# A four-layer gated cross-attention and mixture-of-experts kernel: the last experts with units on partitions, down products that give tokens, identity products in TensorE's waits, new order tables

## The chip, the cores and the metric

The kernel runs on the 8 cores of one Trainium2 chip. Each core takes an eighth of the batch (8 sequences of 64 tokens, width 128) with all the weights, and the cores do not talk to each other. The metric is device microseconds of the slowest core.

## The reference, cut to what matters

Four layers, each a gated cross-attention and then a gated mixture of experts, all in float32:

```
for l in 0..3:
    x = x + tanh(g_xattn[l]) * xattn_l(layernorm(x), ctx)
    x = x + tanh(g_ffn[l])   * ffn_l(layernorm(x))
```

The first three expert layers are `silu(y @ gate) * (y @ up) @ down` summed over experts with routing factors (top 6 of 32, top 2 of 8, top 2 of 8) and a shared expert. The last one, which the change rewrites, has 4 experts of 256 units with a layernorm of their hidden units:

```
h_norm = layer_norm(h, rn_g, rn_b)
g = softmax(h_norm @ router_w.T); top2_w, top2_idx = top_k(g, 2); top2_w /= sum(top2_w) + 1e-8
hid = relu(layer_norm(einsum('bsd,edh->bseh', h, w1), ln_g, ln_b))
expert_out = einsum('bseh,ehd->bsed', hid, w2)
return layer_norm(sum of the two chosen experts * top2_w, on_g, on_b)
```

## The kernel before, in words

A core's 512 tokens are 4 tiles of 128, in two groups g of two tiles (256 tokens). The phases are A0, F0, A1, F1, A2, F2, A3, F3 (A attention, F experts), each run for g = 0 and g = 1, so `F2.1` is the third expert layer for the second group. While one group is in its experts, the other is in an attention.

Each phase is written as small generator programs, one an engine (`frontF0.0`: norm turned, router, routing; `upF0.0`: gate and up products; `downF0.0`: down products; `gateF0.0`: silu on ScalarE and VectorE; `scaleF0.0`: routing factors on POOL; `norm...`: layernorms). `in_turn` weaves the programs of an engine into one instruction stream by a table written out by hand (`TENSOR_ORDER`, `SCALAR_ORDER`, `VECTOR_ORDER`, `POOL_ORDER`): each word runs one program on to its next `yield`. Each engine runs its own stream strictly in order, with waits on semaphores between the engines.

Expert chunks: F0 has 17, F1 18, F2 9, a group each. A chunk is 128 hidden units. L1598 and L1599 are its gate and up products (weights stationary, the 256 tokens of `yT` moving), L1658 the tanh on ScalarE, L1697 and L1704 two VectorE operations that give `prod` (units on partitions, 128 x 256), L1687 POOL's multiplication by the routing factor, L1615 the down product, accumulated in one bank over the chunks:

```
nc.tensor.matmul(d_bank[:, 0:GC], weight(K, p, j, 2), V.prod[...], start=j == 0, stop=j == J - 1)
```

Its result has features on partitions. So at the end of the phase ScalarE copies it, scaled by the gate (L1661), TensorE turns its two tiles (L1620), and VectorE adds it to X (L1709), which releases the next layernorm (`x_done`).

The last experts (F3) in the kernel before: tokens are on partitions. `up(i)` makes the 1024 hidden units of tile i (L1923), ScalarE squares them with a sum for each expert (L1990), VectorE makes the variance, POOL its power of -1/2 (L640, the `power` helper of all norms), VectorE scales them to z (L2040), TensorE turns z in 16 transposes (L1967), ScalarE applies gain, bias and relu (L2008), TensorE makes the down products (L1978, `hid` stationary), VectorE mixes the experts (L2053), and the norm of the result follows. The mean of each token's units is removed by centring w1 once (`prepare`, VectorE). `route_second` is 13 small VectorE operations from L1820 on. Thirty products of the identity with itself (L1929) stand in `F3.1`, ten ahead of its first transposes and twenty after its up products; nothing reads them.

Loads are issued by SyncE in one fixed order. PSUM has 8 banks: 0, 1 and 3 for up products, 2 (D_BANK) for down, 3 (R_BANK) for routing, 4 to 7 for attention. L730, L740 and L996 are products of keys and values (`keysA0` to `keysA2`), L786 is POOL's spreading of keys for A0 and A1, L806 A0's and A1's scores, L847 their queries.

## Time and profile before

| | us |
|---|---|
| median of 3 runs | 285.81 (285.28 to 285.96) |
| the profiled execution | 284.04 |
| its span on the slowest core | 282.3 (all cores 278.8 to 282.3) |
| TensorE busy in it | 242.6 |
| VectorE busy in it | 201.0 |
| ScalarE / POOL busy in it | 113.1 / 109.1 |

The span runs from the first to the last instruction; the run's time is 1.7 us longer. PE is TensorE's matmuls, PEld its weight loads, DVE VectorE, ACT ScalarE, POOL GpSimd. A float32 product is two instructions, a transpose one. The duration of a matmul includes its latency, so a run of them takes less than their sum.

### The profile page before, as it was taken

The page shows a single profiled execution, that of the slowest core. Times are in us where ns is not written, and L with a number is a line of the kernel's source. Part 1 is how long each engine was busy: PE and PEld are TensorE (multiplying, and loading weights), DVE is VectorE, ACT ScalarE, POOL GpSimd, SP SyncE. Part 2 cuts the span into 40 slices and gives each one's busy share as a digit, 9 for nine tenths or more (in the row PEclk, how much of TensorE's full clock was granted, in tenths as well). Part 3 has the DMA queues.
Part 4 walks back from the last instruction along what each step waited for, and adds up shares of the span by engine and source line. Part 5 has one row for each costly group of instructions (what it writes and reads, how often), then busy time and mean ns, then how long its engine had stood idle before and what let it go on. Part 6 is the DMA issues. An engine that isn't in the chain of part 4 may idle for free.

```text
span 282.3 us, 5049 instructions; the slowest of 8 cores (278.8 to 282.3 us)
## 1 busy us (share of the span) xinstructions
PE 242.6 (86%) x1802; PEld 184.8 (65%) x1802; DVE 201.0 (71%) x654; ACT 113.1 (40%) x265; POOL 109.1 (39%) x163
## 2 busy tenths in 40 slices
PE   0698878999998999799999999999489996887972
PEld 0345664788857888488887787788346763755761
DVE  7609659989987768767888897666556777695274
ACT  2265744543225413335234441544245527540450
POOL 3258035059238840074502663702226245013201
PEclk9999999999999999999999999999979999798898
DMA  5993000299538000691005000000000000000000
GB/s 133 248 363 132 3 0 0 70 227 293 222 99 201 4 0 1 180 330 44 0 1 151 3 0 0 0 2 2 0 2 2 0 1 2 1 0 21 0 0 19
DMA packets 6088, 19.47 MB, mean 69 GB/s; under 512 B 1600, under 2 KB 2544, under 8 KB 5680
## 3 DMA queue, kind: packets, MB, share of 16 engines
q1 hardware_dynamic: 6064, 19.16, 23.1%
q8 instruction: 14, 0.23, 0.3%
q14 instruction: 10, 0.08, 0.1%
HBM read 18.81 MB, written 0.34 MB: 68 GB/s over the span
## 4 chain that ended last, share of the span: by engine, by line
PE 52%; DVE 16%; issue 11%; DMA 8%; POOL 6%; ACT 4%; SPq 1%; POOLq 0%; DVEq 0%
PE ps L1615 11%; PE ps L1598 8%; PE ps L1599 7%; DMA work<-c_scratch 4%; DMA rows<-in_rows 2%; DVE expert_yt L623 2%; PE ps L1923 2%; PE ps L665 2%; PE ps L1978 2%; DVE work L1704 2%; POOL work L1687 2%; PE ps L823 1%; POOL attn L786 1%; PE ps L814 1%; DVE work L1697 1%
## 5 line engine op out<-in xcount | busy, mean ns | idle before, releaser
L1687 POOL TENSOR_TENSOR work<-work 128x256 f32<-128x256 f32 x64 | 46.3, 742 | 42.3 <-DMA work<-c_scratch 24.9
L1658 ACT ACTIVATE work<-ps 128x256 f32<-128x256 f32 x88 | 32.8, 383 | 46.3 <-PE ps L1599 46.2
L1697 DVE SCALAR_TENSOR_TENSOR work<-work,ps 128x256 f32<-128x256 f32 x88 | 36.4, 414 | 19.1 <-ACT work L1658 18.8
L1615 PE MATMUL ps<-work,raw 128*128 128x256 f32 x176 | 46.0, 385 | 2.1 <-POOL work L1687 2.1
L1598 PE MATMUL ps<-yT_expert,raw 128*128 128x256 f32 x144 | 44.9, 393 | 0.6 <-ACT vd L1237 0.5
L1599 PE MATMUL ps<-yT_expert,raw 128*128 128x256 f32 x144 | 43.3, 383 | 0.0
L1704 DVE SCALAR_TENSOR_TENSOR work<-work,ps 128x256 f32<-128x256 f32 x88 | 36.6, 416 | 1.7
L1615 PEld LDWEIGHTS ps<-work,raw 128*128 128x128 f32 x176 | 31.4, 190 | 7.3 <-POOL work L1687 2.7
L1599 PEld LDWEIGHTS ps<-yT_expert,raw 128*128 128x128 f32 x144 | 27.7, 192 | 3.8
L1598 PEld LDWEIGHTS ps<-yT_expert,raw 128*128 128x128 f32 x144 | 24.7, 191 | 6.3 <-DVE work L1704 2.4
L786 POOL TENSOR_TENSOR attn<-kT,diag 128x512 f32<-128x512 f32 x16 | 16.3, 1042 | 19.4 <-PE ps L806 14.5
L640 POOL TENSOR_TENSOR raw<-raw,minus_half 128x4 f32<-128x4 f32 (+2 forms) x7 | 7.2, 1021 | 33.5 <-DVE raw L2088 22.1
L640 POOL TENSOR_TENSOR expert_rstd<-expert_rstd,minus_half 128x2 f32<-128x2 f32 x10 | 7.0, 704 | 27.7 <-DVE expert_rstd L617 27.1
L1679 POOL TENSOR_TENSOR work<-yT_expert,work 128x256 f32<-128x256 f32 x16 | 11.9, 757 | 14.5 <-ACT work L1648 13.4
L929 DVE TENSOR_REDUCE attn<-ps 128x16 f32<-128x1024 f32 x8 | 9.8, 1219 | 9.1 <-PE ps L806 9.1
L640 POOL TENSOR_TENSOR attention_rstd<-attention_rstd,minus_half 128x2 f32<-128x2 f32 x8 | 5.8, 722 | 20.2 <-DVE attention_rstd L617 20.1
L881 ACT ACTIVATE attn<-attn 128x1024 f32<-128x1024 f32 x8 | 8.4, 1056 | 9.8 <-DVE attn L941 5.3
L2008 ACT ACTIVATE raw<-ps,cols 128x256 f32<-128x256 f32 x16 | 8.4, 560 | 9.5 <-PE ps L1967 9.2
L886 ACT ACTIVATE attn<-ps 128x1024 f32<-128x1024 f32 x8 | 8.2, 1025 | 9.6 <-PE ps L814 9.6
L814 PE MATMUL ps<-ident,attn 128*128 128x128 f32 x64 | 8.6, 277 | 2.1 <-ACT attn L881 2.1
L1967 PE MATMUL ps<-ident,raw 128*128 128x128 f32 x32 | 6.4, 313 | 4.4 <-DVE raw L2040 3.9
L1598 PE MATMUL ps<-work,raw 128*128 128x256 f32 x32 | 9.9, 391 | 0.2
(239 smaller groups left out, 452.7 us busy)
## 6 DMA issues: line engine op xcount, KB each, us to landing
work<-c_scratch SPq DMA_DIRECT2D x16, 256.0 KB, 6.2
raw<-in_experts SPq DMA_DIRECT2D x3, 1152.0 KB, 14.2
raw<-in_experts SPq DMA_DIRECT2D x4, 768.0 KB, 10.7
work<-c_scratch SPq DMA_DIRECT2D x4, 512.0 KB, 6.2
raw<-in_experts SPq DMA_DIRECT2D x2, 960.0 KB, 13.8
w_x<-in_w_x SPq DMA_DIRECT2D x1, 896.0 KB, 16.5
...
```

What stands on the lines that cost most here:

```text
L640: pool.tensor_tensor(out, source, K.minus_half[:, 0:source.shape[1]], ALU.pow).then_inc(ready, 1)
L786: last = pool.tensor_tensor(V.kbd[i][:, y, :, :], K.kT[p][:, t, y, :].unsqueeze(1).to_broadcast([P, HP, SEQ]), K.diag[:, :].unsqueeze(2).t ...
L814: last = nc.tensor.transpose(bank[PT_SMALL[i][j // 4]][:, (j % 4) * P:(j % 4 + 1) * P], pr[:, j * P:(j + 1) * P], K.ident[:, :])
L929: dve.tensor_reduce(mx, scores_of(i), axis=AX.X, op=ALU.max).then_inc(steps.sem, steps.one())
L1598: mm(bank[:, 0:GC], weight(K, p, j, 0), moving, start=True, stop=True)
L1599: mm(bank[:, GC:2 * GC], weight(K, p, j, 1), moving, start=True, stop=True).then_inc(K.gu_psum.sem, 1)
L1615: nc.tensor.matmul(d_bank[:, 0:GC], weight(K, p, j, 2), V.prod[chunk_number(p, g, j) % PRODS], start=j == 0, stop=j == J - 1).then_inc(K.d ...
L1658: act.activation(V.th[n % 3], K.bank[up_bank(p, g, j)][:, 0:GC], ACT.Tanh, scale=0.5).then_inc(K.th_ready.sem, 1)
L1679: pool.tensor_tensor(V.yc[r % YCS], yT[:, :], V.c[:, r, :], ALU.mult).then_inc(K.yc_made.sem, 1)
L1687: pool.tensor_tensor(prod, prod, V.c[:, r, :], ALU.mult).then_inc(K.hid_made.sem, 1)
L1697: dve.scalar_tensor_tensor(out=V.gate[n % 2], in0=V.th[n % 3], scalar=1.0, in1=bank[:, 0:GC], op0=ALU.add, op1=ALU.mult).then_inc(K.gate_m ...
L1704: dve.scalar_tensor_tensor(out=V.prod[n % PRODS], in0=V.gate[n % 2], scalar=0.5, in1=bank[:, GC:2 * GC], op0=ALU.mult, op1=ALU.mult).then_ ...
```

## The change

1. *Down products give tokens.* In F0, F1 and F2 each down product of 256 tokens becomes two, with 128 tokens of `prod` as the stationary operand and the down weights (128 columns) moving. The bank then holds tokens on partitions: ScalarE's copy and the two transposes at the end go, and the gate's factor moves into VectorE's addition.
2. *The last experts with units on partitions.* The variance of expert e's units of token y is y' G y with G = w1 w1' / 256 (128 x 128, `gram`). TensorE makes G y for all four experts (`quadratic`), VectorE multiplies by y with a sum. With r = (variance + eps) ** -1/2 > 0, relu(g r h + b) = r relu(g h + b / r): the gain g is folded into w1, b / r enters as a product of K = 32 (`shifted`: b on one row of each of four row groups, 1 / r turned to rows in `rootT`), and r goes into the mixing factors. z, its transposes and the squares go; relu is two operations of 128 x 512 on ScalarE and two on VectorE a group.
3. *Preparing it.* `gram` (TensorE, ScalarE) and `gain` (POOL) run once, ordered in among F2.0 and A2.1: eight transposes of w1, eight products for G, two transposes for b, eight transposes back after the gain. F2.1's routing transposes and its wait now stand behind `w3_scaled`.
4. *Identity products.* `IDLE` gives, for programs in the order of their places, how many products of the identity with itself are issued there; L1929's thirty go.
5. *Four new order tables.* One stretch is shown (`gram`, and the down products of F2.0 together at the end of A2.1).

```diff
+IDLE = {
+    "keysA0": (3, 1, 2, 1, 2, 3, 2, 0,),
+    "A0.0": (1, 3, 0,),
+    "A0.1": (0, 3, 2,),
+    "A2.0": (0, 0, 3, 0,),
+    "A3.0": (0, 3, 2, 1, 1, 0,),
+    "A3.1": (0, 0, 3, 1, 3, 1,),
+    "frontF2.1": (1, 1, 1,),
+    "upF0.0": (3, 1, 3,),
+    "upF1.1": (1, 0, 0,),
+    "upF2.0": (0, 1, 0, 0, 0, 0, 1, 0, 0,),
+    "F3.0": (0, 0, 0, 0, 0, 1, 0, 0, 0, 0,),
+    "F3.1": (2, 3, 0, 0, 0, 0, 0, 0,),
+}
...
+upF2.0 A2.1 upF2.0*3 A2.1*2 frontF2.0 A2.1 upF2.0 A2.1 upF2.0 gram*4 A2.1*2 upF2.0 gram upF2.0 gram upF2.0 A2.1 gram
+upF2.0 gram upF2.0 A2.1*2 upF2.0 A2.1 upF2.0 A2.1 gram upF2.0 A2.1*2 downF2.0*2 A2.1 downF2.0 A3.0 downF2.0*6
...
+def idle_products(nc, K, program):
+
+    counts = iter(IDLE.get(program, ()))
+
+    def products(bank):
+        for _ in range(next(counts, 0)):
+            nc.tensor.matmul(bank[:, 0:P], K.ident[:, :], K.ident[:, :], start=True, stop=True)
+
+    return products
...
-        nc.tensor.matmul(d_bank[:, 0:GC], weight(K, p, j, 2), V.prod[chunk_number(p, g, j) % PRODS],
-                         start=j == 0, stop=j == J - 1).then_inc(K.down_done.sem, 1)
-    yield
-    pe.wait_ge(K.dt_ready.sem, K.dt_ready.value(p, g, 1))
-    for i in range(TG):
-        last = nc.tensor.transpose(d_bank[:, i * P:(i + 1) * P], V.dt[:, i * P:(i + 1) * P], K.ident[:, :])
-    last.then_inc(K.outT_psum.sem, 1)
+        prod = V.prod[chunk_number(p, g, j) % PRODS]
+        for i in range(TG):
+            last = nc.tensor.matmul(d_bank[:, i * D:(i + 1) * D], prod[:, i * P:(i + 1) * P], weight(K, p, j, 2),
+                                    start=j == 0 and i == 0, stop=j == J - 1 and i == TG - 1)
...
-    act.activation(V.dt, K.bank[D_BANK][:, 0:GC], ACT.Copy, scale=K.gates[:, 4 + p // 2:5 + p // 2])\
...
+    dve.wait_ge(K.down_done.sem, K.down_done.value(p, g, J))
     x = K.X[:, own(g), :].rearrange("p t d -> p (t d)")
-    dve.tensor_tensor(x, K.bank[D_BANK][:, 0:GC], x, ALU.add).then_inc(L.x_done.sem, 1)
+    dve.scalar_tensor_tensor(out=x, in0=K.bank[D_BANK][:, 0:GC], scalar=K.gates[:, 4 + p // 2:5 + p // 2], in1=x,
+                             op0=ALU.mult, op1=ALU.add).then_inc(L.x_done.sem, 1)
...
+TURN3, QUAD3, ROOT3 = (R_BANK, CC), ((0, 1), (CA, CB)), (R_BANK, CD)
+HID3_ORDER = ((2, 0, 1, 3), (0, 1, 2, 3))
...
+    for x in range(2):
+        yield
+        if x == 0:
+            pe.wait_ge(K.w3_steps, CENTRED)
+            pe.wait_ge(K.c_ready.sem, K.c_ready.ended(F2, 0))
+        else:
+            pe.wait_ge(K.w3T_ready, x)
+        for i in range(4):
+            q = 4 * x + i
+            last = nc.tensor.transpose(bank[:, i * P:(i + 1) * P], K.w1[:, q // 2, q % 2 * P:(q % 2 + 1) * P], K.ident[:, :])
+        last.then_inc(K.w3T_psum, 1)
+    yield
+    pe.wait_ge(K.w3T_ready, 2)
+    for q in range(Q3):
+        last = nc.tensor.matmul(bank[:, q // 2 * P:(q // 2 + 1) * P], K.w1T[:, q, :], K.w1T[:, q, :], start=q % 2 == 0,
+                                stop=q % 2 == 1)
+    last.then_inc(K.gram_psum, 1)
+    yield
+    pe.wait_ge(K.gram_ready, 1)
+    pe.wait_ge(K.w3_steps, W3_PREPARED)
+    for c in range(2):
+        last = nc.tensor.transpose(bank[:, c * P:(c + 1) * P], K.shift_cols[:, c, :, :].rearrange("p e k -> p (e k)"),
+                                   K.ident[:, :])
+    last.then_inc(K.shift3_psum, 1)
+    for x in range(2):
+        yield
+        if x == 0:
+            pe.wait_ge(K.w3T_scaled, 1)
+            pe.wait_ge(K.shift3_ready, 1)
+        else:
+            pe.wait_ge(K.w3_scaled, x)
+        for i in range(4):
+            last = nc.tensor.transpose(bank[:, i * P:(i + 1) * P], K.w1T[:, 4 * x + i, :], K.ident[:, :])
+        last.then_inc(K.w3_psum, 1)
+
+
+def l3_gram_scalar(nc, act, K):
+
...
+    pool.wait_ge(K.gram_psum, 1)
+    pool.tensor_tensor(K.w1T, K.w1T, K.ln3_g.unsqueeze(2).to_broadcast([P, Q3, P]), ALU.mult).then_inc(K.w3T_scaled, 1)
...
+    def quadratic(i):
+        mm(bank[QUAD3[g][i]], yT[:, i * P:(i + 1) * P], K.gram[:, :], start=True, stop=True).then_inc(K.quad_psum.sem, 1)
+
+    def up(e):
+        for c in range(2):
+            mm(bank[e][:, c * GC:(c + 1) * GC], K.w1[:, e, c * P:(c + 1) * P], yT[:, :], start=c == 0, stop=False)
+
+    def shifted(experts):
+        for c in range(2):
+            for e in experts:
+                last = mm(bank[e][:, c * GC:(c + 1) * GC], K.shift3[32 * e:32 * e + 32, c * P:(c + 1) * P],
+                          V.rootT[g][32 * e:32 * e + 32, :], start=False, stop=c == 1, tile_position=(32 * e, 0))
+                if c:
+                    last.then_inc(K.hid_psum.sem, 1)
+
+    idle = idle_products(nc, K, stage_name(p, g))
     if g == 0:
...
+    pe.wait_ge(K.root_made.sem, K.root_made.value(p, g, TG))
...
+        last = nc.tensor.transpose(root_bank[:, i * P:(i + 1) * P], K.root[:, g, i, :, :].rearrange("p e k -> p (e k)"),
+                                   K.ident[:, :])
...
+        ready = (K.hid_scalar, K.hid_vector)[n % 2]
+        pe.wait_ge(ready.sem, ready.value(p, g, n // 2 + 1))
+        for i in range(TG):
+            for c in range(2):
+                last = mm(bank[e][:, i * D:(i + 1) * D], V.hid[n][:, c, i * P:(i + 1) * P], K.w2[:, 2 * e + c, :],
+                          start=c == 0, stop=c == 1)
+        last.then_inc(K.down_done.sem, 1)
...
+        dve.wait_ge(K.quad_psum.sem, K.quad_psum.value(p, g, i + 1))
+        for e in range(E3):
+            last = dve.scalar_tensor_tensor(out=V.product[:, i, e, :], in0=K.bank[QUAD3[g][i]][:, e * D:(e + 1) * D],
+                                            scalar=1.0, in1=L.yt[:, i, :], op0=ALU.mult, op1=ALU.mult,
+                                            accum_out=V.quad[:, g, i, e:e + 1])
+        last.then_inc(K.var_steps.sem, 1)
+
+    def guarded(i):
+        dve.wait_ge(K.var_steps.sem, K.var_steps.value(p, g, 2 * i + 1))
+        dve.tensor_scalar(V.var[:, g, i, :], V.quad[:, g, i, :], 0.0, EPS, ALU.max, ALU.add).then_inc(K.var_steps.sem, 1)
...
+        dve.tensor_tensor(K.root[:, g, i, :, 0], V.var[:, g, i, :], V.rinv[:, g, i, :], ALU.mult).then_inc(K.root_made.sem, 1)
...
+        dve.tensor_scalar(V.hid[n], K.bank[HID3_ORDER[g][n]].rearrange("p (c t) -> p c t", c=2), 0.0, None, ALU.max)\
...
+    dve.tensor_tensor(V.cw[g][:, :, 0:E3], V.cw[g][:, :, 0:E3], V.rinv[:, g, :, :], ALU.mult).then_inc(K.mix_scaled.sem, 1)
```

## Rows read from the trace of the kernel before

**Rows 1.** The page: its head, and part 1 (busy time, share, instructions).

```profile
span 282.3 us, 5049 instructions; the slowest of 8 cores (278.8 to 282.3 us)
...
PE 242.6 (86%) x1802; PEld 184.8 (65%) x1802; DVE 201.0 (71%) x654; ACT 113.1 (40%) x265; POOL 109.1 (39%) x163
```

**Rows 2.** Table of stretches, whole span: length; busy us of each engine; granted clock; DMA.

```profile
50.00:177.00 127.00, 122.22 (x901) 98.63 (x902) 102.15 (x312) 46.32 (x106) 57.02 (x78) 1.00 0.35 101
177.00:200.00 23.00, 22.18 (x234) 18.20 (x234) 14.10 (x36) 10.75 (x23) 7.14 (x10) 1.00 0.01 1
200.00:204.60 4.60, 1.16 (x8) 0.89 (x8) 3.20 (x16) 0.38 (x1) 1.61 (x3) 1.00 0.00 0
204.60:208.20 3.60, 3.60 (x12) 2.51 (x11) 1.97 (x15) 1.05 (x3) 0.52 (x1) 0.53 0.01 2
...
242.00:245.20 3.20, 3.19 (x17) 2.96 (x16) 1.64 (x14) 2.15 (x6) 0.00 (x0) 0.54 0.00 0
...
259.00:262.70 3.70, 3.70 (x8) 1.64 (x8) 0.68 (x4) 0.00 (x0) 0.42 (x1) 0.54 0.02 4
```

**Rows 3.** The chain that ended last, 60 to 80 and 226 to 236: start, us, what.

```profile
70.47 4.32 PE ps L1615 x20
...
229.49 0.48 ACT work L1661
...
230.02 0.45 PE ps L1620 x2
...
230.50 0.43 DVE X L1709
```

**Rows 4.** Groups by form, whole run: busy us, mean ns, idle before.

```profile
L1687 POOL TENSOR_TENSOR work<-work 128x256 f32<-128x256 f32 x64 | 46.3, 742 | 42.3 <-DMA work<-c_scratch 24.9 <-DVE work L1704 17.2
L1615 PE MATMUL ps<-work,raw 128*128 128x256 f32 x176 | 46.0, 385 | 2.1 <-POOL work L1687 2.1
...
L1615 PEld LDWEIGHTS ps<-work,raw 128*128 128x128 f32 x176 | 31.4, 190 | 7.3 <-POOL work L1687 2.7 <-issue 1.0
...
L1168 DVE TENSOR_TENSOR attn<-ps,attn 128x512 f32<-128x512 f32 x4 | 2.8, 690 | 0.1
...
L1138 ACT ACTIVATE attn<-ps 128x512 f32<-128x512 f32 x4 | 2.4, 598 | 2.0 <-PE ps L1036 2.0
```

**Rows 5.** Timeline of the start: start, us, engine, line; in brackets the wait before.

```profile
11.15 2.04 PE L730 MATMUL ps<-cT_first,w_first_c 128*128 128x512 f32 x2 [1.76 <-ACT cT_first L753]
...
14.00 4.05 POOL L786 TENSOR_TENSOR attn<-kT,diag 128x512 f32<-128x512 f32 x4 [4.89 <-ACT kT L757]
...
17.37 2.74 PE L996 MATMUL ps<-ctxT,w_c 128*128 128x512 f32 x6
...
20.04 1.09 PE L806 MATMUL ps<-attn 64*64 64x512 f32 x8
```

**Rows 6.** Timeline beside A3.1.

```profile
240.71 0.66 PE L1967 MATMUL ps<-ident,raw 128*128 128x128 f32 x4 [2.69 <-DVE raw L2040]
```

**Rows 7.** Timeline of F3.1.

```profile
258.20 0.38 ACT L678 ACTIVATE yT_expert<-ps 128x256 f32<-128x256 f32 x1 [4.11 <-PE ps L665]
...
259.10 5.38 PE L1923 MATMUL ps<-raw,yT_expert 128*128 128x512 f32 x8
...
264.31 4.63 PE L1929 MATMUL ps<-ident 128*128 128x128 f32 x40
...
264.56 1.01 POOL L640 TENSOR_TENSOR raw<-raw,minus_half 128x4 f32<-128x4 f32 x1 [5.15 <-DVE raw L2034]
...
270.04 0.16 DVE L1820 TENSOR_REDUCE route<-route 128x2 f32<-128x16 f32 x1
...
272.43 0.18 DVE L1827 SCALAR_TENSOR_TENSOR raw<-route 128x16 f32<-128x16 f32 x1
...
273.33 1.06 PE L1978 MATMUL ps<-raw 128*128 128x128 f32 x8
...
276.91 0.61 DVE L2053 SCALAR_TENSOR_TENSOR raw<-ps,raw 128x128 f32<-128x128 f32 x2 [0.55 <-PE ps L1978]
```

More of the change, by code:

```diff
@@ L714, in small_context_tensor @@
     if p == A0:
+        idle = idle_products(nc, K, "keysA0")
+        for n in range(6):
+            yield
+            pe.wait_ge(K.const_steps, 3)
+            idle(K.bank[3])
         yield
@@ L720, in small_context_tensor @@
         last.then_inc(K.cT_psum, 1)
+        for n in range(2):
+            yield
+            idle(K.bank[3])
         yield
@@ L834, in project @@
             .then_inc(K.proj_psum.sem, 1)
+    idle = idle_products(nc, K, stage_name(p, g))
+    for n in range(2):
+        yield
+        pe.wait_ge(K.const_steps, 3)
+        attention_banks_free(pe, K, p, g)
+        idle(bank[CC])
     yield
@@ L1078, in project @@
         last.then_inc(K.proj_psum.sem, 1)
+    idle = idle_products(nc, K, stage_name(p, g))
+    for n in range(2):
+        yield
+        attention_banks_free(pe, K, p, g)
+        idle(bank[CC])
     yield
@@ L1088, in l2_tensor @@
     queries(1)
+    yield
+    idle(bank[CC])
     yield
@@ L1320, in project @@
             .then_inc(K.proj_psum.sem, 1)
+    idle = idle_products(nc, K, stage_name(p, g))
+    for n in range(2):
+        yield
+        attention_banks_free(pe, K, p, g)
+        idle(bank[CC])
     yield
@@ L1330, in l3_tensor @@
     projected(1)
+    for n in range(3):
+        yield
+        idle(bank[CC])
     yield
@@ L1547, in experts_front_tensor @@
     last.then_inc(K.logits_psum.sem, 1)
+    if (p, g) == (F2, 1):
+        idle = idle_products(nc, K, "front" + stage_name(p, g))
+        for n in range(3):
+            yield
+            pe.wait_ge(K.w3_scaled, 2)
+            idle(K.bank[CW_BANK[p]])
     yield
@@ new lines, in l3_gram_scalar @@
+def l3_gram_scalar(nc, act, K):
+    bank = K.bank[R_BANK]
+    for x in range(2):
+        yield
+        act.wait_ge(K.w3T_psum, x + 1)
+        act.activation(K.w1T[:, 4 * x:4 * x + 4, :], bank.rearrange("p (q d) -> p q d", q=4), ACT.Copy).then_inc(K.w3T_ready, 1)
+    yield
+    act.wait_ge(K.gram_psum, 1)
+    act.activation(K.gram[:, :], bank, ACT.Copy, scale=1.0 / HID3).then_inc(K.gram_ready, 1)
+    yield
+    act.wait_ge(K.shift3_psum, 1)
+    act.activation(K.shift3[:, :], bank[:, 0:HID3], ACT.Copy).then_inc(K.shift3_ready, 1)
+    for x in range(2):
+        yield
+        act.wait_ge(K.w3_psum, x + 1)
+        act.activation(K.w1[:, 2 * x:2 * x + 2, :].rearrange("p e h -> p (e h)"), bank, ACT.Copy).then_inc(K.w3_scaled, 1)
@@ new lines, in l3_experts_tensor @@
+        shifted(HID3_ORDER[g])
+    else:
+        shifted(HID3_ORDER[g][:E3 - 1])
+        yield
+        up(e)
+        shifted((e,))
+    for n, e in enumerate(HID3_ORDER[g]):
+        if g:
+            yield
+            idle(bank[QUAD3[g][0]])
+        yield
+        ready = (K.hid_scalar, K.hid_vector)[n % 2]
+        pe.wait_ge(ready.sem, ready.value(p, g, n // 2 + 1))
+        for i in range(TG):
+            for c in range(2):
+                last = mm(bank[e][:, i * D:(i + 1) * D], V.hid[n][:, c, i * P:(i + 1) * P], K.w2[:, 2 * e + c, :],
+                          start=c == 0, stop=c == 1)
+        last.then_inc(K.down_done.sem, 1)
```

389 lines of the change are left out of this document (223 added, 166 removed).

## The prediction, made before the change was run

> **What bounds the kernel now.** I began with the page's head and its first part [rows 1]: the profiled core spans 282.3 us, TensorE is busy 242.6 us of it and VectorE 201.0, so TensorE is the likely bound, but not everywhere. The second view was the table of stretches [rows 2]. It cuts the span into four kinds. From 50 to 177 us TensorE is busy 122.22 of 127 us at a granted clock of 1.00: here only TensorE work counts. From 200 to 204.6 it is busy 1.16 of 4.60 us: a handoff in which nothing is queued that could run. In three short stretches (204.6 to 208.2, 242 to 245.2, 259 to 262.7) it is busy throughout at a clock of 0.53, 0.54 and 0.54, almost all at the lower level of 1.2 GHz; each follows a gap in its work. The third view, the chain that ended last around two ends of stages [rows 3], shows what follows the last down product: a ScalarE copy 0.48, two transposes 0.45, a VectorE addition 0.43. The fourth was the timeline of the start and of the last stage [rows 5, 7], where TensorE mostly waits for somebody: 4.63 us of its work from 264.31 on is filler already (the identity products of L1929).
>
> **The start (idle products).** The first key product starts at 11.15, released by ScalarE [rows 5]. It takes 2.04 us for 512 columns, where six instructions of the same width, from 17.37 on, take 2.74, that is 0.43 each and 0.86 a product. So it ran at half rate although the profile grants 1.00 there. TensorE works through from 11.15 to 17.37, 6.2 us; at half rate throughout that is 3.1 us lost, with the transposes before it some 3.4. L806, the first scores, starts at 20.04. The 18 identity products ahead of and among these steps would run while TensorE has nothing else, from the moment the identity exists (about 2 us). If they lift the clock, the scores start about 3 us earlier; the POOL spreads that they need (L786, 14.00 to 18.05 [rows 5]) move up with the key copy by 1.2 us and would then end at 16.9, just ahead. But there is a gap of about 2 us until 11.15 in which the clock may fall back. Bounds: 0 and -3.4. I take **-2.2**.
>
> **Down products that give tokens.** 88 chunks (176 instructions, two to a float32 product [rows 4]). Before, a chunk costs 4.32/10 = 0.432 us [rows 3]. After, it is two products of 128 columns, four instructions. The nearest rows: 40 such instructions back to back in 4.63 us [rows 7], 0.116 each and 0.463 a chunk, +0.031; and eight of them, an expert's downs with their stationary operand just made, in 1.06 [rows 7], 0.53 a chunk, +0.10. `prod` now is the stationary operand, so each wait for it also holds back a load; but in the run of 20 instructions [rows 3] nothing waits, and I take the first: 88 x 0.031 = +2.7 (bounds +1.3, for 0.447 a chunk without the run's last latency, and +8.6). Twelve transposes of L1620 go, 0.116 each: -1.4. The handoff at each of six stage ends loses the copy, the transposes and three gaps, 1.0 us. At the end of F2.1 [rows 3] nothing covers it, and A3.1's norm starts right behind: -1.0. At the other five the other group's products fill TensorE; I count -0.2 each, -1.0. The ScalarE copy and the change of VectorE's addition into one with a scale are hidden. Sum **-0.7**.
>
> **Gram matrices and gain.** `gram` adds 18 transposes (0.116) and 8 products of 128 columns (0.23) to TensorE, 3.9 us, six copies to ScalarE (0.60 each, as L1138 [rows 4]), and 128x1024 elements to POOL, about 3 us by L1687's 0.742 for 256 [rows 4]. ScalarE is busy 10.75 and POOL 7.14 of the 23 us there [rows 2], so both are cover; POOL's `gain` stands ahead of `normF2.1` in its queue, and F2.1's routing waits for `w3_scaled`, which costs nothing unless the chain of about 10 us (copies, gain, copies) ends after 204. TensorE is busy 22.18 of 23 us between 177 and 200, so its 3.9 us are paid. In return the order holds all nine down products of F2.0 (9 x 0.463 = 4.2 us) back to the end of A2.1: they lie where TensorE now idles 3.4 us [rows 2]; I count -3.1. With that gap gone the low clock of 204.6 to 208.2 should be gone: 3.6 x (1 - 0.53) = -1.7. Sum **-0.9** (bounds -4 and +4: the x of F2.0 now comes later, and A3.0 starts from it).
>
> **F3.0 beside A3.1, 231 to 255.** TensorE waits 2.69 us for VectorE's scaling L2040, whose results it must transpose [rows 6], and then runs 3.2 us at 0.54 [rows 2], a loss of 1.5. Both belong to what is removed: no z, no turning of z. VectorE does not get much lighter: eight scalings of 256 columns go, eight products of 128 columns with a sum come (0.305 each as L2053's two in 0.61 [rows 7]; no row of VectorE shows one with a sum, so up to twice that), and two relus of 0.69 (L1168's size [rows 4]). ScalarE loses eight squares and eight relus for three copies. TensorE exchanges 16 transposes (1.9) for two products of 512 columns (1.7) and eight shift products. Of 4.2 us I take **-3.0** (bounds -0.5 and -6).
>
> **The shift products.** Eight of K = 32 and 256 columns. One after the other they cost 8 x 0.43 = 3.45; if the four row groups run side by side, 0.86. The trace has side-by-side work only in quarters of rows and columns: L806's eight instructions of 512 columns take 1.09 us together where eight in turn would take 8 x 0.43 = 3.44 [rows 5], a factor of three. I take 1.0 in the sum.
>
> The Trainium skill, "TensorE: Matmul & The Clock Gate", Part 3, states that four row tiles of K = 32 ran 3.07 times as fast as in turn; by that they would cost an estimated 1.1 us. The trace's L806 agrees, for another shape of tile.
>
> **F3.1, the last stage.** Before [rows 7]: yT ready 258.58; products from 259.10 for 5.38 us, the first half at the low clock; squares, variance, POOL's power 1.01, scaling, twice, until about 270.1; transposes, relus and downs in turn; the last mixing 276.91 to 277.52; end 282.3. After, from the same 258.58: first quadratic product 259.5, second 260.35 (0.86 each at full rate, in L1923's form); four VectorE products to 260.85, guard 0.17, POOL 1.01; the second tile's to 262.3, its POOL power to 263.55; roots 263.8; two transposes 264.15; copy 264.6; shifts 265.6. The eight up products (3.45) fit between 260.35 and 263.85. VectorE then needs route_second, 2.57 us as now (270.04 to 272.61), and the scaling: 266.6; its two relus of 0.69 end 268.0. ScalarE's two end 266.8. Downs are 1.0 an expert: 266.25 to 270.4. The last mixing ends 271.1 instead of 277.52: -6.4. The clock: five identity products before the transposes instead of ten, and now nothing between 255 and 258 holds it better than before; if it is low again for the first 3.7 us, up to 1.7 us come back, +0.8 in the sum. **-5.6** (bounds -7 and -3; serial shifts would hide half behind route_second).
>
> **Other idle products.** 43 lie outside the start, 0.23 each, 9.9 us, in places where TensorE waits. F0.0's seven and A0.1's five lie early, where I did not find a wait for each. I charge **+0.5** (0 to +3).
>
> **Sum**: -2.2 - 0.7 - 0.9 - 3.0 - 5.6 + 0.5 = -11.9. The profiled run took 284.04 us for a span of 282.3; the median of the runs shown is 285.81, 1.8 above. I carry the difference over: 285.8 - 11.9 = **273.9, say 274.0 us**; span about 270.4.
>
> **Rivals.**
> *A, the middle takes half back.* The bounds above together (chunks half way, +0.035 more; gram +2 net; A3.1 only -1.5) cost 3.1 + 2.9 + 1.5 more, 7.5: the time is 281, and between mine and it near 280. For it: the middle is saturated [rows 2]. Against: nothing in a run of down products waits. 0.17.
> *B, the clock does not follow the fillers.* Before, the ten identity products ahead of F3.1's transposes did not keep it up at 259 [rows 2]. Then 2.2, 1.7, 1.5 of the gains go and F3.1 gives 0.9 less: +6.3, 280. 0.08.
> *C, more gain:* all lower bounds at the start and in A3.1, 268 to 269. 0.06.
> *D, slower: late loads.* Every chunk's loads wait for `prod`, and two loads of 0.19 [rows 4] stand bare in each: 0.38 x 79 chunks before F2.1's last = 30 us. It decides from 0.14 us a chunk on, since 11.9/88 = 0.135. Against: loads are pulled under running products (loads and products overlap in 184.8 and 242.6 busy us [rows 1]), and several products are usually ready. 0.03.
> *E, slower: a denser TensorE lowers its clock.* Between 50 and 177 us the granted clock is 1.00 with TensorE busy 96% of the time [rows 2]. Each hundredth less would cost 1.2 us there; from 0.90 on it eats the whole sum. 0.03.
>
> The Trainium skill (same page, Part 1) tells of a peak-current limiter at 13/16 of the clock once three cores of a die run dense matmuls; an estimate by that figure is 28 us more between 50 and 177. This trace, with all eight cores at work, disagrees: 1.00.
>
> **Chances.** My case (270 to 277.5) 0.63, A 0.17, B 0.08, C 0.06, D 0.03, E 0.03. The range 269.5 to 281 holds the first three and a part of C. Faster by over 0.3% (about what a measurement of this kernel can tell from no change): all but D, E and a sliver of A: 0.92; same 0.02; slower 0.06.
>
> **What would show it.** Right: the first key product in 0.9 us and L806's successor near 17; clock 1.00 between 200 and 210; no wait of TensorE for VectorE above 1 us in F3.0; from F3.1's yT to the end 18 us instead of 282.3 - 258.6 = 23.7; a down chunk at 0.46 in a run. Wrong: `w3_scaled` waited for at F2.1's routing; shifts at 0.43 each in turn; TensorE busy above 97% from 50 to 177 and that stretch longer by over 4 us.

## The result, and the profile after

The changed kernel takes **294.24 us** (293.8 to 295.2, 5 executions) against 285.81 of the kernel before (285.28 to 287.02, 5 executions on the same chip): ratio 1.030, 95% interval 1.025 to 1.034. It is slower by 3%, where 274.0 us was forecast. In each of these five executions at least one pair of cores ran at the lower clock shown below, so the ratio contains it; executions without it came only in later measurements, at 277.3 and 278.0 us.

The page's head, busy times and clock row, of the slowest core (core 3):

```profile
span 291.4 us, 5626 instructions; the slowest of 8 cores (269.9 to 291.4 us)
...
PE 271.1 (93%) x2088; PEld 222.9 (76%) x2088; DVE 205.7 (71%) x681; ACT 102.1 (35%) x223; POOL 111.1 (38%) x165
...
PEclk9999999998888888888888888888888999999998
```

TensorE is busy 93% of the span where it was 86% [rows 1], and 23 of the clock's 40 digits are 8. The view by core (span and mean granted clock of each) tells why one should not stop at the slowest:

```profile
core 0: 272.4 us, clock 0.995
core 1: 274.4 us, clock 0.987
core 2: 290.8 us, clock 0.893
core 3: 291.4 us, clock 0.894
core 4: 276.4 us, clock 0.985
core 5: 271.0 us, clock 0.994
core 6: 269.9 us, clock 0.996
core 7: 271.8 us, clock 0.995
```

Six cores end at 270 to 276 us, all earlier than any core of before (278.8 to 282.3 [rows 1]). Two neighbours end 19 us later at a mean clock of 0.89. The table of stretches of core 2 (length; PE, PEld, DVE, ACT, POOL busy; granted clock; DMA share; GB/s) shows when:

```profile
60.00:64.00 4.00, 4.00 (x25) 3.55 (x25) 3.67 (x12) 1.54 (x5) 4.00 (x7) 1.00 1.01 324
64.00:65.00 1.00, 1.00 (x11) 1.00 (x10) 0.97 (x3) 0.00 (x0) 1.00 (x2) 0.87 0.99 323
65.00:100.00 35.00, 35.00 (x236) 28.37 (x235) 25.36 (x78) 11.36 (x24) 12.60 (x18) 0.81 0.36 102
100.00:177.00 77.00, 76.77 (x570) 65.20 (x570) 54.45 (x159) 23.99 (x55) 27.13 (x38) 0.81 0.19 65
...
200.00:223.00 23.00, 23.00 (x260) 21.01 (x260) 12.41 (x36) 8.74 (x18) 4.70 (x6) 0.81 0.01 1
223.00:225.00 2.00, 1.89 (x12) 1.58 (x12) 1.59 (x7) 0.41 (x2) 1.21 (x2) 0.93 0.01 4
225.00:250.00 25.00, 22.50 (x154) 16.93 (x153) 18.27 (x69) 11.00 (x29) 10.60 (x14) 1.00 0.01 2
```

The clock falls once, from 1.00 to 0.81. The 0.87 of the second row puts the fall near 64.3 us, the 0.93 of the sixth row shown its end near 223.7: some 159.5 us. 0.81 is neither the full clock nor the lower level of 1.2 GHz (0.50), but between them. It is not the half rate of [rows 2], which is gone: the same stretches on core 0, which did not fall, are

```profile
50.00:177.00 127.00, 121.17 (x1005) 103.56 (x1003) 101.23 (x309) 44.12 (x102) 58.45 (x82) 1.00 0.35 101
177.00:200.00 23.00, 21.40 (x254) 18.46 (x253) 14.61 (x34) 12.07 (x25) 8.16 (x10) 1.00 0.01 1
200.00:204.60 4.60, 4.60 (x40) 4.52 (x40) 2.87 (x15) 0.38 (x1) 0.90 (x2) 1.00 0.00 0
204.60:208.20 3.60, 3.12 (x20) 2.24 (x18) 2.93 (x17) 1.05 (x3) 1.23 (x2) 1.00 0.01 2
242.00:245.20 3.20, 3.20 (x22) 2.19 (x22) 2.79 (x18) 1.45 (x4) 0.00 (x0) 1.00 0.00 0
```

What the parts of the change gave is read on core 0 of both kernels, both without the fall. The transposes of each layernorm's result mark the stages' starts. First the kernel before (L665; the lines are F0.0, then A2.1, F2.1, A3.0, F3.0, F3.1), then the changed one (L697, in the same order):

```profile
36.44 0.44 PE L665 MATMUL ps<-ident,expert_yt 128*128 128x128 f32 x2 [1.44 <-DVE expert_yt L623]
...
181.64 0.41 PE L665 MATMUL ps<-ident,attention_yt 128*128 128x128 f32 x2 [0.48 <-DVE attention_yt L623]
202.81 0.44 PE L665 MATMUL ps<-ident,expert_yt 128*128 128x128 f32 x2 [3.01 <-DVE expert_yt L623]
204.46 0.45 PE L665 MATMUL ps<-ident,attention_yt 128*128 128x128 f32 x2
229.33 0.41 PE L665 MATMUL ps<-ident,expert_yt 128*128 128x128 f32 x2
...
257.75 0.41 PE L665 MATMUL ps<-ident,expert_yt 128*128 128x128 f32 x2 [0.89 <-DVE expert_yt L623]
```

```profile
34.22 0.44 PE L697 MATMUL ps<-ident,expert_yt 128*128 128x128 f32 x2 [0.65 <-DVE expert_yt L655]
...
179.03 0.41 PE L697 MATMUL ps<-ident,attention_yt 128*128 128x128 f32 x2 [1.52 <-DVE attention_yt L655]
202.54 0.38 PE L697 MATMUL ps<-ident,expert_yt 128*128 128x128 f32 x2
205.96 0.41 PE L697 MATMUL ps<-ident,attention_yt 128*128 128x128 f32 x2 [0.48 <-DVE attention_yt L655]
228.36 0.38 PE L697 MATMUL ps<-ident,expert_yt 128*128 128x128 f32 x2
...
253.62 0.41 PE L697 MATMUL ps<-ident,expert_yt 128*128 128x128 f32 x2 [0.77 <-DVE expert_yt L655]
```

| stretch, core 0 | before | after | difference |
|---|---|---|---|
| start to F0.0's transposes | 36.44 | 34.22 | -2.2 |
| to A2.1's | 145.20 | 144.81 | -0.4 |
| to F3.0's | 47.69 | 49.33 | +1.6 |
| to F3.1's | 28.42 | 25.26 | -3.2 |
| to the end | 24.55 | 18.78 | -5.8 |
| sum | 282.3 | 272.4 | -9.9 |

### The profile page after: what moved, and what is told of

It is laid out like the page before. It is cut to its first block, busy times and chain, and to the rows that moved or that the text cites. A ratio compares the mean times of both kernels' runs of the same rounds, so it can differ in the third digit from the quotient of the medians.

```text
span 291.4 us, 5626 instructions; the slowest of 8 cores (269.9 to 291.4 us)
## 1 busy us (share of the span) xinstructions
PE 271.1 (93%) x2088; PEld 222.9 (76%) x2088; DVE 205.7 (71%) x681; ACT 102.1 (35%) x223; POOL 111.1 (38%) x165
## 4 chain that ended last, share of the span: by engine, by line
PE 60%; DVE 11%; issue 9%; DMA 8%; POOL 7%; SPq 2%; ACT 2%; POOLq 0%; DVEq 0%
PE ps L1709 11%; PE ps L1690 11%; PE ps L1691 10%; DMA work<-c_scratch 4%; DMA rows<-in_rows 2%; POOL work L1773 2%; PE ps L861 2%; PE ps L728 2%; PE ps L697 2%; DVE expert_yt L655 2%; PE ps L1140 1%; PE ps L869 1%; PE ps L1099 1%; PE ps L878 1%; PE ps L1070 1%
## 5 line engine op out<-in xcount | busy, mean ns | idle before, releaser
L1773 POOL TENSOR_TENSOR work<-work 128x256 f32<-128x256 f32 x64 | 44.8, 728 | 57.3 <-DMA work<-c_scratch 45.7
L1709 PE MATMUL ps<-raw,work 128*128 128x128 f32 x352 | 54.2, 305 | 0.2 <-DVE work L1790 0.2
L1709 PEld LDWEIGHTS ps<-raw,work 128*128 128x128 f32 x352 | 51.2, 218 | 2.3 <-DVE work L1790 0.6
L1690 PE MATMUL ps<-yT_expert,raw 128*128 128x256 f32 x144 | 49.9, 433 | 0.5 <-DVE work L1790 0.5
L1691 PE MATMUL ps<-yT_expert,raw 128*128 128x256 f32 x144 | 48.5, 422 | 0.0
L1691 PEld LDWEIGHTS ps<-yT_expert,raw 128*128 128x128 f32 x144 | 30.9, 215 | 5.3
L1690 PEld LDWEIGHTS ps<-yT_expert,raw 128*128 128x128 f32 x144 | 26.4, 215 | 7.0 <-DVE work L1790 2.6
L728 PE MATMUL ps<-ident 128*128 128x128 f32 x120 | 19.8, 308 | 1.6 <-POOL ident L2350 1.6
L728 PEld LDWEIGHTS ps<-ident 128*128 128x128 f32 x120 | 18.1, 221 | 2.2 <-POOL ident L2350 1.6
L655 DVE TENSOR_SCALAR expert_yt<-X,expert_mv,expert_rstd 128x128 f32<-128x128 f32 x16 | 7.8, 530 | 3.8 <-POOL expert_rstd L672 3.8
L1690 PE MATMUL ps<-work,raw 128*128 128x256 f32 x32 | 10.4, 410 | 0.0
L878 PEld LDWEIGHTS ps<-vd_small,attn 128*64 128x64 f32 x256 | 8.8, 146 | 2.0 <-issue 0.7
```

The costliest lines, as they stand in the source:

```text
L655: last = dve.tensor_scalar(L.yt[:, i, :], K.X[:, t, :], L.mv[:, i, 0:1], L.rstd[:, 1, i:i + 1], ALU.subtract, ALU.mult)
L728: nc.tensor.matmul(bank[:, 0:P], K.ident[:, :], K.ident[:, :], start=True, stop=True)
L1690: mm(bank[:, 0:GC], weight(K, p, j, 0), moving, start=True, stop=True)
L1691: mm(bank[:, GC:2 * GC], weight(K, p, j, 1), moving, start=True, stop=True).then_inc(K.gu_psum.sem, 1)
L1709: last = nc.tensor.matmul(d_bank[:, i * D:(i + 1) * D], prod[:, i * P:(i + 1) * P], weight(K, p, j, 2), start=j == 0 and i == 0, stop=j == ...
L1773: pool.tensor_tensor(prod, prod, V.c[:, r, :], ALU.mult).then_inc(K.hid_made.sem, 1)
```

## The experiments

The question is what brings the fall to 0.81. Theories in turn: **I**, the identity products bring it; **D**, the swapped down products do; **O**, the new orders alone; **G**, a pause of TensorE at 58 us and the dense run behind it; **C**, the chip; **L** and **S**, why sixteen products help (**H**, **K**, **P**, **R** and **D2** are the opposites named in single runs). All runs, each beside the kernel before on its chip (chips 1, 2, 1 again, 3, 4; "first" is the chip of the result above). "Fallen" counts executions in which at least one pair of cores had a mean clock under 0.93; the last column is the time of the others, and the median is of both kinds together.

| kernel | chip | executions | fallen | median | unfallen |
|---|---|---|---|---|---|
| before | all | 56 | 2 | 285.8 | 282.9 to 288.3 |
| changed | first, 3, 4 | 16 | 14 | 294.2 | 278.0, 277.3 |
| e1 no identity products | 1 | 6 | 5 | 299.4 | 281.1 |
| e2 old downs | 1 | 5 | 5 | 298.9 | none |
| e3 before, new downs | 1 | 10 | 3 | 286.9 | 284.8 to 289.4 |
| e4 both undone | 1 | 6 | 6 | 304.2 | none |
| e5, e13 power ahead | 2 | 4 | 0 | 276.8 | 275.9 to 278.7 |
| the same | 3 | 5 | 4 | 293.3 | 277.0 |
| e6, e14 16 products | 2, 3 | 9 | 0 | 277.0 | 275.9 to 278.6 |
| e7 before, with a pause | 2 | 4 | 0 | 288.3 | 288.0 to 289.3 |
| e8 pause by order | 1 | 6 | 3 | 288.5 | 278.5 to 280.6 |
| e9 = e5 without identity | 1 | 4 | 1 | 280.9 | 280.3 to 281.3 |
| e10 = e5 with old downs | 1 | 4 | 3 | 297.7 | 282.7 |
| e11 8 products | 1 | 4 | 3 | 293.6 | 276.0 |
| e15 before, denser | 3 | 11 | 0 | 285.0 | 283.0 to 286.3 |
| e16 16 weight products | 4 | 5 | 0 | 277.0 | 276.4 to 277.8 |
| e17 run split | 4 | 7 | 5 | 293.9 | 278.2, 277.5 |

**The parts undone.** e1 empties the table of identity products:

```diff
-IDLE = {
-    "keysA0": (3, 1, 2, 1, 2, 3, 2, 0,),
...
+IDLE = {}
```

e2 puts the old down products into the changed kernel:

```diff
-        prod = V.prod[chunk_number(p, g, j) % PRODS]
-        for i in range(TG):
-            last = nc.tensor.matmul(d_bank[:, i * D:(i + 1) * D], prod[:, i * P:(i + 1) * P], weight(K, p, j, 2),
...
+        nc.tensor.matmul(d_bank[:, 0:GC], weight(K, p, j, 2), V.prod[chunk_number(p, g, j) % PRODS],
+                         start=j == 0, stop=j == J - 1).then_inc(K.down_done.sem, 1)
```

(the scaled copy by VectorE into a spare buffer, the transposes right behind the last down product). In e2 and e4 the copy is VectorE's, where the kernel before has ScalarE make it. e4 has both edits; e3 is the reverse of e2's, made to the kernel before with its own orders.

> The changed kernel with no identity product at all. In the changed kernel a pair of cores or more falls to a granted clock of 0.81 at about 64 us and stays there for 159 us; undisturbed cores take 270 to 276 us. Theory I (the identity products make TensorE dense enough): no core falls to 0.81, mean clocks 0.96 to 0.98, time 275 to 280 us. Theory D (the swapped down products, with twice the weight loads, draw the current): the 0.81 stays on some cores in most executions, 292 to 297 us. Theory O (the tighter orders alone): as D.

> The changed kernel with the down products of the kernel before (weights stationary, 256 tokens moving, then a scaled copy and two transposes; the copy on VectorE, directly ahead of the addition, so about 1 us more at each of six stage ends). Theory D: no core at 0.81, 276 to 281 us. Theories I and O: some cores at 0.81, 294 to 300 us.

> The kernel before with only the swapped down products (tokens on partitions, gate in the addition), old order tables. Theory D: some cores fall to 0.81 in most executions, 295 us or more. Theories I and O: no core at 0.81; the forecast's own sum for this part is -0.7 us, bounds -3 to +6: 283 to 288 us.

> Both undone: no identity products and the down products of the kernel before, with the new order tables and the new last experts. Theories I and D: no core at 0.81, 278 to 284 us. Theory O: some cores at 0.81, above 290 us.

Fallen: e1 5 of 6, e2 5 of 5, e4 6 of 6. Neither the identity products nor the swapped downs are needed for the fall: I and D are out as sole causes, and what e4 still has over the kernel before is the new orders, VectorE's copy, the last experts and their preparation. On all 22 fallen cores of the six profiled executions that fell, the clock falls between 64.1 and 66.4 us, long before the last experts, so the orders (and with them the work that they bring together early) are left by elimination. e3 falls in 3 of 10, which is not clear of the 2 of 20 of the kernel before on the same chip, so a part of D in the old orders stays possible. Its ratio for the rest is 0.998 (0.995 to 1.001): under the old orders the new downs are worth 0.5 us, which cannot be told from nothing.

**The pause.** At 58 us the changed kernel's TensorE pauses. Core 2, POOL, VectorE and TensorE:

```profile
55.62 2.04 POOL L841 TENSOR_TENSOR attn<-kT,diag 128x512 f32<-128x512 f32 x2
...
57.62 0.69 POOL L672 TENSOR_TENSOR expert_rstd<-expert_rstd,minus_half 128x2 f32<-128x2 f32 x1
...
58.43 1.35 DVE L655 TENSOR_SCALAR expert_yt<-X,expert_mv,expert_rstd 128x128 f32<-128x128 f32 x2 [1.77 <-POOL expert_rstd L672]
...
59.84 0.44 PE L697 MATMUL ps<-ident,expert_yt 128*128 128x128 f32 x2 [1.88 <-DVE expert_yt L655]
```

F0.1's power stands behind a key spreading in POOL's queue, VectorE waits for it, TensorE for VectorE. Then six gate and up products and five down chunks run without a gap, and in the down chunks the clock falls. The twenty instructions of the five chunks on core 2, and on core 0, which did not fall:

```profile
63.22 2.73 PE L1709 MATMUL ps<-raw,work 128*128 128x128 f32 x20
```

```profile
64.58 2.48 PE L1709 MATMUL ps<-raw,work 128*128 128x128 f32 x20
```

e5 moves the power ahead; e6 fills the pause; e7 gives the kernel before a pause of 1.97 us at 62.7 us by an order alone (the three edits in this order):

```diff
-... scaleF0.0*3 spreadA1.0.1 normF0.1 scaleF0.0*13
+... scaleF0.0*3 normF0.1 spreadA1.0.1 scaleF0.0*13
```

```diff
     yield
+    if (p, g) == (F0, 1):
+        for _ in range(16):
+            mm(front[:, 0:P], K.ident[:, :], K.ident[:, :], start=True, stop=True)
     pe.wait_ge(L.y_ready.sem, L.y_ready.value(p, g, 1))
```

```diff
-... downF0.0 upF0.0*3 downF0.0*3 upF0.0 frontF0.1 upF0.0 frontF0.1
+... downF0.0 upF0.0*3 frontF0.1 downF0.0*3 upF0.0*2 frontF0.1
```

> The changed kernel with one word of POOL's order moved: F0.1's power of -1/2 (L672, 0.69 us) stands ahead of the spreading of keys for A1.0 (L841, 2.04 us) and no longer behind it. In the changed kernel TensorE pauses for 1.78 us at 59.3 us on core 1 for the yT that waits on this power, runs dense behind the pause, and at 64 us the granted clock of a pair of cores falls to 0.81 for 159.5 us. Theory G (a pause and then a dense run brings the fall): the pause shrinks below 0.3 us, no pair falls at 64 us in most executions, and the time is 272 to 277 us, 0.955 to 0.97 of before. Theory H (the clock falls from the whole density since the start, or from the four tables at large, whatever this pause does): a pair still falls in every execution, the time is 293 to 296 us. Between them: it falls, but later, and the time lies at 280 to 290 us.

> The changed kernel with 16 products of the identity (32 instructions, 1.8 us at full clock) in the 1.78 us pause ahead of F0.1's first transposes, so TensorE does not pause there, while it draws more in all. Theory G (pause and then dense run): no fall at 64 us in most executions, 272 to 277 us. Theory H (density alone): it falls at least as often and as early as in the changed kernel, at 62 to 64 us, and the time is 293 to 297 us. If e5_power_ahead is cured and this one is not, the step up from a pause is not what counts but how much TensorE has done.

> The kernel before with one word of TensorE's order moved: F0.1's first transposes stand ahead of three down chunks and one up chunk instead of behind them, so TensorE pauses for some 2.4 us at 62.3 us and runs dense behind it; nothing else is changed. Theory G: pairs of cores fall to 0.81 at 64 to 68 us in more than half of the executions (the kernel before: in 2 of 18), and those take 301 to 311 us. Theory H: the pause costs at most 2.4 us, and as few executions fall as before: a median of 286 to 288.5 us.

e5 and e6 showed no fall, 276.8 and 276.9 us, ratios 0.973 (0.966 to 0.979) and 0.972 (0.966 to 0.978). That looked like theory G, although e5's pause had only shrunk (1.26 us on core 1, where 1.78 had been), not to under 0.3 as expected. e7 did not fall either and cost 4.0 us (1.013, 1.006 to 1.020). Core 1 of e7, the pause and what follows:

```profile
64.64 0.44 PE L665 MATMUL ps<-ident,expert_yt 128*128 128x128 f32 x2 [1.97 <-DVE expert_yt L623]
...
66.71 1.06 PE L1598 MATMUL ps<-yT_expert,raw 128*128 128x256 f32 x2
```

Its up products take 1.06 us a pair instead of 0.59 for some 3 us, the half rate, so a pause there has its own price. That it does not by itself bring the fall rests on these four executions, and on chip 2 nothing fell: the changed kernel had not been tried there, so all three runs left the question open.

> The kernel of e5_power_ahead (power ahead of the spreading, 276.8 us) with F0.1's first transposes moved ahead of one down chunk and two up chunks in TensorE's order: the same work, but the pause that e5 shortened to 1.26 us grows again, to some 2.5 to 3 us at 57 us, this time made by TensorE's order. Theory G (pause and dense run, whatever makes the pause): pairs of cores fall to 0.81 at 60 to 64 us in most executions and the time is 291 to 297 us. Theory P (not the pause itself: POOL's order or the moment at which the power runs): no pair falls and the time is that of e5 plus 0.5 to 2 us, 277 to 279 us.

> The kernel of e5_power_ahead without any identity products (IDLE empty). Theory G: as the pause at 58 us is short, pairs fall in at most 1 of 4 executions, where the changed kernel without identity products (e1) had 5 of 6. The undisturbed time is then the price of the identity products: e1's one undisturbed execution says 281 us, so 279 to 283 us, 3 to 6 us above e5. Rival (they are worth only the 2.2 us forecast at the start): 278.5 to 279.5 us.

> The kernel of e5_power_ahead with the old down products (features on partitions, a copy on VectorE and two transposes at the end of a phase). Theory G: pairs fall in at most 1 of 4 executions, where the same without the moved power (e2) had 5 of 5. The undisturbed time is the price of the swapped down products within the new orders: the forecast's sum says 0.7 us (277.5 us); the undisturbed cores of e2 (276.8 and 279.7 against 271 us) say 5 to 8 us (281 to 285 us).

> The changed kernel with 8 products of the identity ahead of F0.1's first transposes. The 16 of e6 took 3.73 us, 2 us more than the pause, and delayed the rest; 8 take 1.9 us, which is the pause. Theory G: no fall in most executions, and 1 to 2 us less than e6's 276.9 us: 274.5 to 276.5 us. If it is how much TensorE has done in all that brings the fall, this one falls no less than the changed kernel, 293 to 296 us.

```diff
-... downF0.0 upF0.0*2 frontF0.1 upF0.0*3 upF0.1
+... frontF0.1 downF0.0 upF0.0*2 upF0.0*3 upF0.1
```

is e8's edit (on top of e5's); e11 has `range(8)` in e6's loop. e8's pause grew to between 2.7 and 3.6 us and 3 of 6 fell; e11 has no pause at all (on core 7 its eight products take 1.95 us from 61.01, and the transposes start at 62.81) and 3 of 4 fell; e10, whose pause is about 0.6 us on most cores, 3 of 4. Theory G is wrong: the pause is not needed. e9 fell in 1 of 4, as G had said, where e1 had 5 of 6. So the place of the power may still change how often it falls: on chip 1 the three kernels with it moved (e8, e9, e10) fell in 7 of 14, the four others made from the changed kernel (e1, e2, e4, e11) in 19 of 21. No run follows that up.

**The chip, and what sixteen products do.** e12 and e18 are the changed kernel unchanged, e13 is e5, e14 is e6. e15 puts six identity products ahead of F0.0's first transposes and seven ahead of its routing's in the kernel before.

> The changed kernel unchanged, on the same chip as the next three. Theory K (a property of this kernel on any chip): pairs of cores fall in nearly every execution, 293 to 296 us. Theory C (the chip decides): on a chip where it does not fall it takes 274 to 277 us.

> The kernel of e5_power_ahead again, beside the changed kernel on one chip. If the pause at 58 us matters (theory G): falls in at most 1 of 5 executions while e12 falls in nearly all, 275 to 279 us. If the chip decided (theory C): it falls as often as e12 does.

> The kernel of e6_pause_filled again (16 identity products, 3.7 us, in the pause), beside the changed kernel on one chip. Theory G: as e13, 275 to 279 us. Theory C, or density: it falls as often as e12 or oftener, 294 to 297 us, as e11 with 8 products did in 3 of 4.

> The kernel before with 13 identity products in the two pauses of TensorE at 35 and 48.5 us (1.44 and 1.51 us) and nothing else. If density ahead of 50 us brings the fall, it falls in at least a third of the executions (the kernel before: 2 of 39 so far), those at 300 to 311 us. If not, it is the kernel before within 0.5 us, 0.998 to 1.002.

On chip 3 the changed kernel fell in 5 of 6 and e13 in 4 of 5: e5's edit is no cure, and its clean sheet is most likely chip 2's. e14 fell in 0 of 5 beside them, ratio 0.971 (0.966 to 0.975). e15 did not fall in 11 executions (0.997, 0.994 to 1.000): filling TensorE's two pauses at 35 and 48.5 us does not bring the fall to the old orders.

> The kernel of e6 and e14 (16 products in the pause ahead of F0.1's first transposes, which showed no fall in 9 executions), but the products are of two blocks of expert weights, 128 x 128, in place of the identity with itself: the same number, the same shape, the same time, results that nothing reads. Theory L (the identity products relieve because they are light work, with operands nearly all zero): with weights the falls are back, in at least half of the executions, 293 to 298 us. Theory S (they relieve because they shift and fill, whatever they multiply): no fall, 276.5 to 278.5 us.

> The changed kernel with the run of five down chunks at 63.2 us broken up: two, an up chunk, two, an up chunk, two, an up chunk, then the eight as before. The same work in all. Theory R (the run of down chunks brings the fall): falls in at most 1 of 5 executions, 273 to 278 us. Theory D2 (any dense work of TensorE at that place does): it falls as often as e18, at the same 63 to 66 us, 293 to 296 us.

> The changed kernel unchanged, on the same chip as e16 and e17: falls in nearly every execution (so far 10 of 11), 293 to 296 us. If it does not fall here, the chip is one that does not, and the other two say nothing of a cure.

```diff
-            mm(front[:, 0:P], K.ident[:, :], K.ident[:, :], start=True, stop=True)
+            mm(front[:, 0:P], weight(K, p, 1, 0), weight(K, p, 1, 1), start=True, stop=True)
```

```diff
-... frontF0.1 downF0.0*5 upF0.1*2 downF0.0 upF0.1 downF0.0*8
+... frontF0.1 downF0.0*2 upF0.1 downF0.0*2 upF0.1 downF0.0*2 upF0.1 downF0.0*8
```

On chip 4 the changed kernel fell in 4 of 5. e17 fell in 5 of 7: the run of five down chunks is not needed, though in the changed kernel the clock falls in it (the execution of e17 that was traced did not fall). e16 fell in 0 of 5, ratio 0.970 (0.967 to 0.974): with real weights for operands the sixteen products help just as well, so they do not help by being light (theory S, not L). Beside falling controls on the same chip (9 of 11) the sixteen fell in 0 of 10. What sixteen do beside filling: they take 3.73 us where 1.8 had been expected, 2 us longer than the pause, so the next up products come late and VectorE runs dry. Stretches of core 3, first of e12 (fallen), then of e14:

```profile
58.00:62.00 4.00, 2.41 (x12) 1.69 (x11) 2.91 (x7) 0.84 (x3) 4.00 (x7) 1.00 1.01 249
62.00:64.00 2.00, 2.00 (x13) 1.81 (x12) 1.90 (x6) 0.97 (x3) 2.00 (x4) 1.00 1.07 341
64.00:66.00 2.00, 2.00 (x18) 2.00 (x18) 1.80 (x8) 0.50 (x2) 2.00 (x4) 0.90 0.96 355
```

```profile
58.00:62.00 4.00, 4.00 (x35) 3.92 (x34) 3.19 (x7) 0.39 (x1) 4.00 (x6) 1.00 0.98 355
62.00:64.00 2.00, 2.00 (x13) 1.82 (x12) 0.18 (x1) 0.60 (x2) 2.00 (x4) 1.00 1.02 373
64.00:66.00 2.00, 2.00 (x16) 1.87 (x15) 1.97 (x6) 0.89 (x4) 1.52 (x3) 1.00 1.03 300
```

From 62 to 64 us TensorE, POOL and the DMA engines are as busy in both; VectorE is busy 1.90 us in e12 and 0.18 in e14 (0.64 in e16, but 1.83 in e11, whose eight products did not help; the traced executions of e14, e16 and e11 all did not fall). That separates these four kernels, but VectorE's rest alone is not what saves them. e8 has it too, some 2 us earlier; its core 0:

```profile
60.00:62.00 2.00, 2.00 (x12) 1.79 (x12) 0.35 (x1) 0.38 (x1) 2.00 (x3) 1.00 1.04 326
```

e8 fell in 3 of 6 (this traced execution did not). The kernel before speaks for caution from the other side: from 65 to 70 us all four are busy in its core 0 too (TensorE 4.87, VectorE 4.76 and POOL 5.00 of 5 us, 319 GB/s) and it falls in 2 of 56.

## Why the prediction was wrong, point by point

**The step that failed** is the one that let the granted clock of 1.00 between 50 and 177 us stand in the changed kernel: rival E, given 0.03. It was argued from one profile, in which TensorE was busy 96% of that stretch at 1.00 [rows 2]. But that share did not change (121.17 of 127 us on core 0, at 1.00 there too), so the average share that the argument used is not what decides. On core 2, which fell, TensorE is busy 124.89 of these 127 us at a mean clock of 0.83: the prediction's own sign of being wrong (over 97%) came, by the clock and not by its chunks. The fall comes between 64 and 66.4 us and not again, so it hangs on what lies ahead of that, and whether it comes in one execution is chance: 2 of 56 before, 14 of 16 after. One pair out of four is enough, since the slowest core is the time.

Its price had been put at 1.2 us for each hundredth of clock in 127 us. The stretch at 0.81 lasts 159.5 us, and the fallen cores end at 291.1, 19.0 us above the median of the other six (272.1): 1.0 us a hundredth. By executions it is 294.2 against 277.3 and 278.0, some 16.5 of the 20.2 us by which the forecast was off. 0.19 x 159.5 = 30.3 would be the loss of a TensorE with no wait; some 11 of it must lie in waits that it no longer has (it is busy 23.00 of 23 us from 200 to 223).

The Trainium skill, "TensorE: Matmul & The Clock Gate", Part 1, tells of a peak-current limiter that takes a whole die to 13/16 (0.8125) within some 5 to 20 us of a third core starting dense matmuls. The level agrees with the 0.81 here. The rest disagrees: all eight cores are dense from 11 us on, the fall comes near 64, and it takes cores 2 and 3 while core 0 of the same die stays at 1.00 and core 1 too, but for some 3 us at half rate. The prediction weighed this rule and set it aside because the trace of before did not show it; one profile could not show a thing that 2 of 56 executions had.

**The sum of the rest** was -11.9. On core 0 it is -9.9; the two executions of the changed kernel without a fall took 278.0 and 277.3, 7.4 and 8.1 below the 285.4 beside them, so without a fall the forecast would have been 3 to 4 us too good. Its terms were off by more than the 2 us of core 0, in both directions, and partly cancelled, which is luck:

- *Start, -2.2:* measured -2.2 on core 0, and the mechanism is seen:

```profile
11.20 1.10 PE L785 MATMUL ps<-cT_first,w_first_c 128*128 128x512 f32 x2 [2.02 <-ACT cT_first L808]
...
17.37 1.09 PE L861 MATMUL ps<-attn 64*64 64x512 f32 x8
```

The first key product takes 1.10 us instead of 2.04 (0.9 was forecast), the scores start at 17.37 instead of 20.04 [rows 5] (near 17).
- *Down products, -0.7:* a run of five chunks occupies TensorE from 64.58 to 66.89 on core 0, 0.462 a chunk, where 0.463 was taken. From F0.0 to A2.1 the kernel gains 0.4, where the terms for 70 chunks, eight transposes, four handoffs and the other identity products come to a loss of 0.5 to 1; e3 prices the swap alone at -0.5 (-1.4 to +0.4). Under the new orders the old downs cost 4 to 7 us more (e10's one unfallen execution 282.7, against 275.9 to 278.7 of e5, which it is made from). VectorE's copy is a part of that; that the orders lean on a handoff without transposes was not tested.
- *Gram, gain and the held downs, -0.9:* the term that was off: the stretch to F3.0's transposes measures +1.6, so 2.5 us too good. TensorE's gap is filled and the half rate gone, as forecast (4.60 of 4.60 busy at 1.00, then 1.00 where it was 0.53 [rows 2]). What was mis-sized is what was noted as a bound: F2.0's X comes later. From A2.1's transposes to A3.0's it takes 26.93 us instead of 22.82, +4.1; the stretch behind gives 2.5 back. The +1.6 lies inside the bound that went with the term (+4), and the gram part of rival A (+2 net) was near the truth.
- *F3.0 beside A3.1, -3.0:* the stretch measures -3.2, but F2.1's end lies in it, for which another -1.0 had been counted, so 0.8 too good. X is added at 230.50 in the kernel before [rows 3], 1.17 behind F3.0's transposes, and 0.20 behind them now:

```profile
228.56 0.48 DVE L1795 SCALAR_TENSOR_TENSOR X<-ps,rows,X 128x256 f32<-128x256 f32 x1 [0.51 <-PE ps L1709]
```

  No wait for VectorE over 0.6 us, clock 1.00 from 242 to 245.2, as forecast.
- *F3.1, -5.6:* -5.8. From yT (254.44) to the end 18.0 us; 18 was forecast. The rows:

```profile
254.06 0.38 ACT L710 ACTIVATE yT_expert<-ps 128x256 f32<-128x256 f32 x1 [4.44 <-PE ps L697]
...
254.50 1.98 PE L2075 MATMUL ps<-gram,yT_expert 128*128 128x512 f32 x4 [0.47 <-ACT yT_expert L710]
...
256.68 3.70 PE L2079 MATMUL ps<-yT_expert,raw 128*128 128x256 f32 x16
...
261.17 1.15 PE L2084 MATMUL ps<-raw,shift 32*128 32x256 f32 x16 [0.57 <-ACT raw L2203]
...
266.83 0.61 DVE L2272 SCALAR_TENSOR_TENSOR raw<-ps,raw 128x128 f32<-128x128 f32 x2 [0.28 <-PE ps L2181]
```

The eight shift products take 1.15 us together (1.0 taken, 3.45 in turn), and nothing that TensorE does there runs at the low clock (1.00 to its last instruction).
- *The slowest of eight:* core 1 runs its up products behind the pause at 58 us at half rate for some 3 us (1.06 us a pair, not 0.59) and ends 2 us after core 0, core 4 at 276.4. In the two unfallen executions the slowest cores span 275.7 and 274.8 us. The pause, which the sum did not have, may be a part of the 3 us between core 0 and them, and so may the spread that the eight cores have before too [rows 1]; they were not told apart.

Rivals A to D: none decided. `w3_scaled` was not waited for and no run of downs waits for its loads. B is refuted by the rows above, where the clock follows the fillers, and by e1 and e9: without identity products the unfallen times are 281.1 and 280.3 to 281.3, so they are worth some 3 to 4 us.

**What stays open:** what ahead of 64 us brings the fall. Shown: not the identity products, not the swapped downs, not the pause, not the run of five chunks: none of these is needed; sixteen products at 58 us, whatever their operands, delay what follows by some 2 us and remove it (0 of 14 on three chips, 10 of them beside a control that fell). Not separated: the new orders from the last experts' code, though that one runs long after the fall; which of the orders matters; and chip 2 was never tried with the changed kernel itself. That the simultaneous load of TensorE, VectorE, POOL and DMA is behind it was only argued, and the kernel before has that load at 65 to 70 us and seldom falls.
